# Cross-attention queries: one rotary product for two heads, the exchange of halves at the keys

### What does this kernel compute?

```python
def _rope(x, L):
    ...
    x1, x2 = (x[..., :half], x[..., half:])
    return jnp.concatenate([x1 * cos - x2 * sin, x1 * sin + x2 * cos], axis=-1)
...
kv_c = kv @ W_kvc
q_c = q @ W_dq
q_nope = (q_c @ W_uq).reshape(b, lq, H, HD).transpose(0, 2, 1, 3)
q_rope = (q_c @ W_qr).reshape(b, lq, H, R).transpose(0, 2, 1, 3)
k_nope = (kv_c @ W_uk).reshape(b, lk, H, HD)
v = (kv_c @ W_uv).reshape(b, lk, H, HD)
k_rope = kv_c @ W_kr
q_rope = _rope(q_rope, lq)
k_rope = _rope(k_rope, lk)
scores = (jnp.einsum('bhqd,bkhd->bhqk', q_nope, k_nope) + jnp.einsum('bhqr,bkr->bhqk', q_rope, k_rope)) * scale
```

### What does the change do?

In `queries` two heads form a pair. One product of 128 output rows holds the rotary parts of both heads (64 rows each), so a pair has 9 rotary products where it had 18. VectorE applies the tables with four operations of 64 rows a pair (cosines and sines for each head) where it had two of 128 rows; cosines land in the rows 0 to 63 of qr, sines in the rows 64 to 127, the halves not exchanged. The table holds 64 columns a kind, and is broadcast over the batches. The weights of a pair come in two loads of 1,024 and 640 columns where they were two of 1,024; they are split in three pieces, and the plain parts, and the results in PSUM, have two sets of buffers. The key, whose copy in the rows 64 to 127 was the same as that in 0 to 63, has its halves exchanged there: one addition of 64 rows becomes two of 32.

```diff
@@ -123,19 +123,19 @@
         qcT = pair("qcT", [P, QCC, HT])
-        hw = [sb(f"hw{i}", [P, 1024]) for i in range(2)]
-        w = [pair(f"w{i}", [P, 1024]) for i in range(2)]
-        qn = pair("qn", [P, HT])
-        hw_in = (s.hw_in0, s.hw_in1)
+        UK, WIDTH = (2 * QC, QC), (2 * QC + KVC, QC + KVC)
+        hw = [sb(f"hw{i}", [P, WIDTH[i]]) for i in range(2)]
+        w = [pair(f"w{i}", [P, WIDTH[i]]) for i in range(2)]
+        qn = [pair(f"qn{i}", [P, HT]) for i in range(2)]
+        hw_in, hw_free = (s.hw_in0, s.hw_in1), (s.hw_free0, s.hw_free1)
+        NOPE, TURNED, QA, PAIRS = (0, 6), 1, ((2, 3), (4, 5)), XH // 2
         TILES = HT // P
-        def each_head(engine, body):
-            with engine.Fori(0, XH // 2 - 1) as hp:
-                body(hp * 2, 0, True)
-                body(hp * 2 + 1, 1, True)
-            body(XH - 2, 0, True)
-            body(XH - 1, 1, False)
+        def each_pair(engine, body):
+            with engine.Fori(0, PAIRS - 1) as p:
+                body(p, True)
+            body(PAIRS - 1, False)
@@ -146,10 +146,10 @@
                     sp.dma_start(x[:], d.x[bass.ds(half * HT + t * P, P), :]).then_inc(s.x_in, 16)
-                with sp.Fori(0, XH // 2) as hp:
+                with sp.Fori(0, PAIRS) as p:
                     for i in range(2):
-                        sp.wait_ge(s.hw_free, hp * 2 + i + 1)
-                        sp.dma_start(hw[i][:], d.head_w[hp * 2 + i]).then_inc(hw_in[i], 16)
+                        sp.wait_ge(hw_free[i], p + 1)
+                        sp.dma_start(hw[i][:], (d.head_wa, d.head_wb)[i][p]).then_inc(hw_in[i], 16)
                 wkvc, cT, w_in, ctx_in = ctx_parts
@@ -159,42 +159,73 @@
                 v.sem_inc(s.rope_free, 1)
-                v.sem_inc(s.hw_free, 2)
+                v.sem_inc(s.hw_free0, 1)
+                v.sem_inc(s.hw_free1, 1)
                 with v.Fori(0, TILES) as t:
...
-                def split_weights(h, side):
-                    v.wait_ge(s.w_hi, h + 1)
-                    v.tensor_tensor(w[side][1][:], hw[side][:], w[side][0][:], ALU.subtract).then_inc(s.w_lo, 1)
-                    v.wait_ge(s.w_lo, h + 1)
-                    v.sem_inc(s.hw_free, 1)
-                split_weights(0, 0)
-                def body(h, side, follows):
-                    v.wait_ge(s.qn_hi, h + 1)
-                    v.tensor_tensor(qn[1][:], ps[0][:], qn[0][:], ALU.subtract).then_inc(s.qn_lo, 1)
+                def split(side, cols, count):
+                    v.wait_ge(s.w_hi, count)
+                    v.tensor_tensor(w[side][1][:, cols], hw[side][:, cols], w[side][0][:, cols], ALU.subtract).then_inc(s.w_lo, 1)
+                def release(side, count):
+                    v.wait_ge(s.w_lo, count)
+                    v.sem_inc(hw_free[side], 1)
+                def split_qn(side, count):
+                    v.wait_ge(s.qn_hi, count)
+                    v.tensor_tensor(qn[side][1][:], ps[NOPE[side]][:], qn[side][0][:], ALU.subtract).then_inc(s.qn_lo, 1)
+                def turn(p, side):
+                    rows = slice(side * R, (side + 1) * R)
+                    for k in range(2):
+                        op = v.tensor_tensor(qr[k * R:(k + 1) * R, :, at(2 * p + side), :].rearrange("p b h q -> p b (h q)"),
+                                             ps[TURNED][rows, :].rearrange("p (b q) -> p b q", q=LQ),
+                                             cst.rope_q[rows, k, :].unsqueeze(1).broadcast_to([R, HALF_B, LQ]), ALU.mult)
+                    return op
+                def take(p, side):
+                    v.wait_ge(s.qa_done, 4 * p + 2 * side + 2)
+                    v.tensor_copy(qa[:, 1, :, at(2 * p + side), :].rearrange("p b h q -> p b (h q)"),
+                                  ps[QA[side][1]][:].rearrange("p (b q) -> p b q", q=LQ)).then_inc(s.qa_free, 1)
+                split(0, slice(0, UK[0]), 1)
+                split(0, slice(UK[0], WIDTH[0]), 2)
+                release(0, 2)
+                split(1, slice(0, WIDTH[1]), 3)
+                release(1, 3)
+                def body(p, follows):
+                    split_qn(0, 2 * p + 1)
+                    v.wait_ge(s.rope_done, p + 1)
+                    turn(p, 0)
                     if follows:
-                        split_weights(h + 1, 1 - side)
-                    v.wait_ge(s.rope_done, h + 1)
-                    v.tensor_tensor(qr[:, :, at(h), :].rearrange("p b h q -> p b (h q)"),
-                                    ps[1][:].rearrange("p (b q) -> p b q", q=LQ),
-                                    cst.rope_q[:].rearrange("p (b q) -> p b q", q=LQ), ALU.mult).then_inc(s.rope_free, 1)
-                    v.wait_ge(s.qa_done, 2 * h + 2)
-                    v.tensor_copy(qa[:, 1, :, at(h), :].rearrange("p b h q -> p b (h q)"),
-                                  ps[3][:].rearrange("p (b q) -> p b q", q=LQ)).then_inc(s.qa_free, 1)
-                each_head(v, body)
+                        split(0, slice(0, UK[0]), 3 * p + 4)
+                    split_qn(1, 2 * p + 2)
+                    take(p, 0)
+                    turn(p, 1).then_inc(s.rope_free, 1)
+                    if follows:
+                        split(0, slice(UK[0], WIDTH[0]), 3 * p + 5)
+                        release(0, 3 * p + 5)
+                    take(p, 1)
+                    if follows:
+                        split(1, slice(0, WIDTH[1]), 3 * p + 6)
+                        release(1, 3 * p + 6)
+                each_pair(v, body)
...
                 act.sem_inc(s.x_psum_free, 1)
-                act.sem_inc(s.qa_free, 2)
+                act.sem_inc(s.qa_free, 1)
                 with act.Fori(0, TILES) as t:
@@ -203,27 +234,45 @@
                     cp.then_inc(s.x_psum_free, 1)
-                def split_weights(h, side):
-                    act.wait_ge(hw_in[side], h * 8 + (16 - 8 * side))
-                    act.activation(w[side][0][:], hw[side][:], ACT.Copy).then_inc(s.w_hi, 1)
-                split_weights(0, 0)
+                def split(side, cols, count):
+                    act.wait_ge(hw_in[side], count)
+                    act.activation(w[side][0][:, cols], hw[side][:, cols], ACT.Copy).then_inc(s.w_hi, 1)
+                def round_qn(p, side):
+                    act.wait_ge(s.nope_done, 2 * p + side + 1)
+                    act.activation(qn[side][0][:], ps[NOPE[side]][:], ACT.Copy).then_inc(s.qn_hi, 1)
+                def take(p, side):
+                    act.wait_ge(s.qa_done, 4 * p + 2 * side + 1)
+                    act.activation(qa[:, 0, :, at(2 * p + side), :].rearrange("p b h q -> p b (h q)"),
+                                   ps[QA[side][0]][:].rearrange("p (b q) -> p b q", q=LQ), ACT.Copy).then_inc(s.qa_free, 1)
+                split(0, slice(0, UK[0]), 16)
+                split(0, slice(UK[0], WIDTH[0]), 16)
+                split(1, slice(0, WIDTH[1]), 16)
                 for m in range(QCC):
...
-                def body(h, side, follows):
-                    act.wait_ge(s.nope_done, h + 1)
-                    act.activation(qn[0][:], ps[0][:], ACT.Copy).then_inc(s.qn_hi, 1)
+                def body(p, follows):
+                    round_qn(p, 0)
                     if follows:
-                        act.wait_ge(s.qa_free, 2 * h + 2)
-                        split_weights(h + 1, 1 - side)
-                    act.wait_ge(s.qa_done, 2 * h + 1)
-                    act.activation(qa[:, 0, :, at(h), :].rearrange("p b h q -> p b (h q)"),
-                                   ps[2][:].rearrange("p (b q) -> p b q", q=LQ), ACT.Copy).then_inc(s.qa_free, 1)
-                each_head(act, body)
+                        act.wait_ge(s.rope_done, p + 1)
+                        split(0, slice(0, UK[0]), p * 16 + 32)
+                    round_qn(p, 1)
+                    take(p, 0)
+                    if follows:
+                        act.wait_ge(s.qa_done, 4 * p + 2)
+                        split(0, slice(UK[0], WIDTH[0]), p * 16 + 32)
+                    take(p, 1)
+                    if follows:
+                        act.wait_ge(s.qa_done, 4 * p + 4)
+                        split(1, slice(0, WIDTH[1]), p * 16 + 32)
+                each_pair(act, body)
@@ -253,21 +302,31 @@
-                def body(h, side, follows):
-                    part = lambda m: [z[:, m * P:(m + 1) * P] for z in w[side]]
+                def body(p, follows):
                     qc = [[z[:, m, :] for z in qcT] for m in range(QCC)]
-                    pe.wait_ge(s.w_lo, h + 1)
-                    pe.wait_ge(s.qn_lo, h + 1)
-                    product(ps[0][:], [part(m) for m in range(QCC)], qc).then_inc(s.nope_done, 1)
-                    pe.wait_ge(s.rope_free, h + 1)
-                    product(ps[1][:], [part(3 + m) for m in range(QCC)], qc).then_inc(s.rope_done, 1)
-                    pe.wait_ge(s.qn_lo, h + 2)
-                    pe.wait_ge(s.qa_free, 2 * h + 2)
```

(39 more changed lines are left out.)

### What did one profiled run look like?

The page is one execution under the profiler, slowest core; times in us unless marked ns, Lnnn a source line. Parts: engine busy times, 40 slices in busy tenths (PEclk is TensorE's granted clock), DMA queues, the critical chain, the costliest instruction groups (busy, mean ns, idle before and its releaser), DMA issues.

```text
span 3642.0 us, 58138 instructions
## 1 busy us (share of the span) xinstructions
PE 3334.7 (92%) x18620; PEld 2868.1 (79%) x18620; DVE 2156.5 (59%) x3492; ACT 1628.7 (45%) x2976; POOL 703.4 (19%) x840
## 2 busy tenths in 40 slices
PE   7999997798794999989499999999999999999986
PEld 6788676687573878855488878888889999999976
DVE  3466523466433444312677767777777777777786
ACT  3233323333221123421366655655556666666665
POOL 0144100244100111011033321111111111222211
PEclk9999998899597999679699999999999999999998
DMA  3443333333133322043377767777778888888887
GB/s 102 151 125 121 103 101 107 104 117 98 35 114 101 110 76 82 21 143 141 118 230 224 224 208 225 240 241 242 242 242 252 257 260 261 269 267 267 286 284 253
DMA packets 227075, 641.22 MB, mean 176 GB/s; under 512 B 26192, under 2 KB 77808, under 8 KB 226960
## 3 DMA queue, kind: packets, MB, share of 16 engines
q1 hardware_dynamic: 190592, 524.75, 42.5%
q0 software_dynamic: 34256, 110.81, 12.5%
q10 hardware_dynamic: 2112, 4.19, 0.3%
HBM read 568.30 MB, written 71.45 MB: 176 GB/s over the span
## 4 chain that ended last, share of the span: by engine, by line
PE 43%; DMA 4%; issue 2%; DVE 1%; ACT 1%; POOL 0%; SPq 0%; POOLq 0%; DVEq 0%; ACTq 0%
PE bank L1833 16%; PE bank L1835 9%; PE bank L1848 5%; PE bank L1850 5%; PE bank L1849 5%; DMA raw<-in_e_w 3%; PE bank L1820 2%; DMA out<-e_y,e_sidx 1%; PE bank L1853 1%; PE bank L1852 1%; DVE e_gu_lo L1712 0%; ACT e_gu_hi L1770 0%; DVE e_dn_lo L1712 0%; POOL tmp_slots L1697 0%; ACT e_dn_hi L1770 0%
## 5 line engine op out<-in xcount | busy, mean ns | idle before, releaser
L1833 PE MATMUL bank<-e_xT,e_gu_hi 128*128 128x512 f32 (+8 forms) x3696 | 766.1, 349 | 17.8 <-DVE e_xT L1719 7.6
L1833 PEld LDWEIGHTS bank<-e_xT,e_gu_hi 128*128 128x128 f32 x3696 | 612.2, 189 | 66.1 <-issue 13.1
L1712 DVE TENSOR_TENSOR e_gu_lo<-raw,e_gu_hi 128x1024 fp32r<-128x1024 f32 x468 | 563.4, 1224 | 117.7 <-ACT e_gu_hi L1770 113.3
L1770 ACT ACTIVATE e_gu_hi<-raw 128x1024 fp32r<-128x1024 f32 x468 | 485.0, 1053 | 119.1 <-DMA raw<-in_e_w 82.2
L1835 PEld LDWEIGHTS bank<-e_xT,e_gu_lo 128*128 128x128 f32 x3696 | 479.7, 190 | 14.3
L1835 PE MATMUL bank<-e_xT,e_gu_lo 128*128 128x256 f32 (+8 forms) x3696 | 485.0, 274 | 0.0
L1712 DVE TENSOR_TENSOR e_dn_lo<-raw,e_dn_hi 128x1024 fp32r<-128x1024 f32 x252 | 308.7, 1225 | 90.4 <-ACT e_dn_hi L1770 84.5
L1848 PE MATMUL bank<-e_dn_hi,e_hT 128*128 128x512 f32 x780 | 317.7, 407 | 7.1 <-POOL e_wcol L1677 7.1
L1850 PE MATMUL bank<-e_dn_hi,e_hT 128*128 128x512 f32 x780 | 309.4, 397 | 0.0
L1849 PE MATMUL bank<-e_dn_lo,e_hT 128*128 128x512 f32 x780 | 309.2, 396 | 0.0
L1770 ACT ACTIVATE e_dn_hi<-raw 128x1024 fp32r<-128x1024 f32 x252 | 265.2, 1052 | 26.6 <-DMA raw<-in_e_w 26.4
(11 more groups left out here) (304 smaller groups left out, 5883.3 us busy)
## 6 DMA issues: line engine op xcount, KB each, us to landing
raw<-in_e_w SPq DMA_DIRECT2D x720, 512.0 KB, 4.7
a_cT<-in_ctxT SPq DMA_DIRECT2D x32, 1024.0 KB, 6.7
h_raw<-in_heads_w SPq DMA_DIRECT2D x48, 512.0 KB, 3.7
q_hw<-in_head_w SPq DMA_DIRECT2D x32, 512.0 KB, 3.2
m_raw<-in_wo SPq DMA_DIRECT2D x64, 256.0 KB, 2.7
tmp_kvr<-c_row SPq DMA_DIRECT2D x32, 384.0 KB, 7.4
q_x<-in_x SPq DMA_DIRECT2D x8, 512.0 KB, 3.3
m_wv<-in_head_v SPq DMA_DIRECT2D x32, 128.0 KB, 2.0
```

What stands on the lines that cost most here:

```text
L1712: v.tensor_tensor(w_at(j)[1][:], raw_at(j)[:], w_at(j)[0][:], ALU.subtract).then_inc(s.w_lo, 1)
L1770: act.activation(w_at(j)[0][:], raw_at(j)[:], ACT.Copy).then_inc(s.w_hi, 1)
L1833: pe.matmul(out[:, :, 0:n], w[0][:, k, :], xT[:, k, :, 0:n], start=(k == 0), stop=False)
```

### How long did it take before?

| what | value |
|---|---|
| median of three runs | 3646.2 us (3642.75 to 3648.77) |
| profiled execution: its own time / span | 3643.61 us / 3642.0 us |
| busy over the span: TensorE, VectorE, ScalarE, GpSimd | 92%, 59%, 45%, 19% |
| TensorE / VectorE / ScalarE busy in 70 to 100 us (query loop, half 0) | 30.00 / 18.32 / 11.62 us of 30 |
| the same in 240 to 300 us (units of `contexts`, half 0) | 57.44 / 39.97 / 20.82 us of 60 |
| granted TensorE clock in both stretches, share of full speed | 1.00 |
| load of one head's weights (512 KB), median from issue to landing | 3.2 us |

### Did it help?

Run time stayed within half a per cent, up by 0.23%.

| | before | after |
|---|---|---|
| median | 3647.5 us (15 runs, 3642.75 to 3653.38) | 3656.24 us (15 runs, 3647.57 to 3662.83) |
| ratio to before | | 1.0023, 95% interval 1.0015 to 1.0031 |
| span of the profiled execution | 3642.0 us | 3660.2 us |
| mean granted TensorE clock | 0.945 | 0.937 |

The kernel became slower by about 9 us, where 16 us off were forecast. The profiled executions lie 18 us apart, more than the medians, so their stages show where the time went rather than how much the median moved.

What follows compares the result with a forecast made beforehand. TensorE was taken to bound the query loop. 28 us saved there less 13 us paid at the keys gave 15 us off, plus 1 us from the smaller table load: 3,630 us, range 3,613 to 3,642.

Steps and rivals of the forecast that it cites:

- The gain: Query loop: sharing the rotary product leaves 39 of a pair's 48 products; 1.75 us x 16 pairs = 28 us saved.
- the wait of the second head's latents: Query loop: the second head's latent products wait for its rounding and subtraction, charged 0.3 us a pair.
- The chain at the keys: Context units, ahead of the scores: VectorE's six key operations outlast five latent products, so TensorE idles about 0.8 us.
- its sum for the gap: Ahead of the scores: six VectorE steps near 0.445 us against five latent products of 0.383 us, about 0.8 us.
- about 0.4 us x 32 units = 13 us: Context units: the third addition in the key chain costs this, all on the path, no later wait absorbing it.
- the strongest way to slower: Query loop: late weight load and VectorE's load stretch the pair to 10.3 us, about 3,650 us; chance of slower 0.07.

### Why was the prediction wrong?

- **The main cause of the measured outcome** is the third addition at the keys, in a chain that TensorE waits for in every unit of the context stage (a unit is one of its 32 rounds). In the old kernel, with the one addition of 64 rows cut into two of 32 and nothing else changed, the time rose by 35.8 us; the changed kernel with this cut alone taken back took 3621.7 us, 25 us less than the old kernel. The rest of the change gains about 25 us, so the two make about 10 us of loss, where 8.7 were measured. Of the 35.8 us about 15 are the operation itself (0.46 us in each of 32 units), and about 21 are TensorE's clock: filling 0.45 us of the longer gap with a product that does nothing else gave 21.2 us back. In the old kernel a gap of about 1.28 us, made by moving one product behind the scores without any added operation, brought the falls of the clock too (3678.4 us, 31.4 us more).
- **The gain was forecast well.** A pair of heads was to take 9.1 us instead of 10.88, 28 us in all with 0.3 us a pair for the wait of the second head's latents; the pair took 9.18 us, the two query stages gained 27.3 us, and that wait was there.
- **The chain at the keys was read rightly, too.** The trace of before named no releaser for TensorE's 0.8 us ahead of the scores; the forecast followed the code to VectorE's chain and said that a third addition lies wholly on the path. It does: 0.46 us a unit, forecast as 0.4. That its sum for the gap came near 0.8 us was partly luck: it set six steps of 0.445 us against five products of 0.383 us, but 0.383 us is the duration of one instruction, and a latent product is two that overlap. In the trace of before the five took 2.32 us and the chain 2.84 us.
- **The step that failed** was "about 0.4 us x 32 units = 13 us", the price of that addition, which measured 35.8 us. The forecast took the rest of the unit as fixed. But the products behind the gap ran slower in nine of the units: after the idle stretch had grown from 0.82 to 1.28 us the granted clock fell, in the unit that was looked at closely from 1.00 to 0.51 for a stretch of 6.69 us. Seven units took about 19.2 us instead of 16.1, two about 17.6 us. The other case that the forecast weighed was in the query loop: a late weight load was named as the strongest way to slower, and ScalarE did wait 1.89 us for it, at no cost to the pair.
- **The range ended at 3,642 us** because no term for the clock stood in the sum, although the row of granted clocks in the page of before already had lower digits in other stages (40 slices of 91 us, in tenths; the eleventh has a 5):

```profile
PEclk9999998899597999679699999999999999999998
```

The Trainium skill, "TensorE: Matmul & The Clock Gate", section "A second HAM failure mode: psum-queue depth-cycling", tells of a kernel whose clock swung between its two levels because TensorE paused briefly but often between groups of products; this trace agrees, with pauses of 1.28 us in units of 16 us.

Left open: why the clock falls in about one unit of three and not in the others. The length of the single stretch does not decide it: with the same 1.28 us the unit from 180.31 us kept 1.00 and the next had 0.82, and a unit with 1.39 us kept 1.00. The old kernel had four units with 1.01 to 1.04 us and no fall in them, while the changed kernel with the filled gap had its one fall at 0.95 us. The changed kernel's times also spread wider (15 us against 11 us before). Its fastest run, 3647.57 us, had the highest mean clock, 0.940, and its slowest, 3662.83 us, the lowest, 0.935; that the number of falls differs from run to run would fit, but only one execution was traced.

### What carries over to other kernels?

When a change lengthens a wait of TensorE inside a tight loop, charge two prices: the wait itself, and the chance that the granted clock drops behind it. Here the second was larger than the first, 21 us against 15 us. Look at what TensorE has to do in the gap: products moved into it, even ones whose result nobody reads, can be worth more than the time that they fill (0.45 us in each of some 28 units here, for 21 us). And an operation cut into two pieces of half the rows cost twice on VectorE here, since 32 rows took the same 0.45 us as 64.

### What did the runs show of the hardware that was not expected?

- Idle stretches of 0.82 us in most units, and of 1.01 to 1.04 us in four, left the granted clock at 1.00 in the kernel before. With stretches of 1.25 to 1.3 us on the mean it fell in 8 to 10 units of each of the three kernels that had them: the changed one, the old one with the addition cut in two, and the old one with a latent product moved behind the scores. In the changed kernel with an unused product in the gap the stretches were 0.85 us, 0.95 us in four units, and there was one fall, in one of these four.
- TensorE had been busy for 1.37 of 1.51 us when its clock fell at about 249.8 us in one unit of the changed kernel, behind an idle stretch of 1.28 us, and it then worked without a pause at 0.51 for about 6.69 us before the clock was back. So the loss shows up in products that look well fed, behind the gap that caused it.
- The last units of half 1 compute no latents, and TensorE spent them at its 1.2 GHz level before the change as well as after it. One of them after, by stretches:

```profile
915.61:937.76 22.15, 14.77 (x70) 13.98 (x70) 11.07 (x23) 4.79 (x10) 6.79 (x9) 0.50 0.07 20
```

  This unit, with 70 matmul instructions, took 22.15 us at half clock; those with 102 took 16.1 us at full clock. Whether products without use would pay there, too, was not tried.
